# ScalarE slot order in a fused attention kernel: pair copy and exponentials ahead of the counts and the normalisation

## The edit

The two counts of the first half of a slot (j=2 of head n+2, j=0 of head n+3) and the normalisation move from the start of ScalarE's slot to behind the exponentials of head n-4. Count j=1 of head n+3 then follows them directly. No instruction is added or taken away, and no other engine's order is touched.

```diff
                     for n in slots(own, older):
-                        for head, j in (counts_in(n, 0) if own else []):
-                            count(head, j)
-                        norms(n)
                         if own and n % G == 0 and 0 <= n - G < HEADS:
                             h0 = n % H - G if n % H else H - G
                             copy(qT[MAX_ROW:MAX_ROW + 2, (n - G) // H % 2, h0:h0 + G, :],
...
                             copy(o_part[:, :], full()[:, 0:P])
                         if own and 0 <= n - LAG < HEADS:
                             exps(n - LAG)
+                        for head, j in (counts_in(n, 0) if own else []):
+                            count(head, j)
+                        norms(n)
                         for head, j in (counts_in(n, 1) if own else []):
                             count(head, j)
```

## The program it belongs to

```python
attn = jax.nn.softmax(scores, axis=-1)
kk = max(1, math.ceil(EPS2 * N))             # 50 of 1024
vals, _ = jax.lax.top_k(attn, kk)
thresh = vals[..., -1:]
mask = (attn >= thresh).astype(attn.dtype)
masked = attn * mask
attn = masked / jnp.maximum(masked.sum(-1, keepdims=True), 1e-09)
out = jnp.einsum('bihk,bjhd->bihd', attn, v)  # indices shortened
```

## Baseline

| what | before |
| --- | --- |
| median time of 3 runs | 4387.65 us |
| profiled execution, its own time | 4390.08 us |
| span of its trace | 4388.3 us |
| TensorE (PE) busy | 3341.1 us (76%) |
| VectorE (DVE) busy | 3318.2 us (76%) |
| ScalarE (ACT) busy | 2507.3 us (57%) |
| GpSimd (POOL) busy | 1515.3 us (35%) |
| mean granted clock of TensorE | 0.716 |

### One profiled run, no edit

How to read it: one execution, slowest core, us unless ns; L and a number is a source line. 1 busy time by engine, 2 the same in 40 slices (tenths; PEclk the granted TensorE clock), 3 DMA queues, 4 the chain that set the end, 5 groups by cost and what they waited for, 6 DMA issues and landing times. The chain is left out here.

```text
span 4388.3 us, 72054 instructions
## 1 busy us (share of the span) xinstructions
PE 3341.1 (76%) x23376; PEld 2601.4 (59%) x23376; DVE 3318.2 (76%) x9003; ACT 2507.3 (57%) x5468; POOL 1515.3 (35%) x3759
## 2 busy tenths in 40 slices
PE   2378887778667888877767888778776788877787
PEld 1256665656555666655655666656554566656566
DVE  5977788895587887889378778888828877888861
ACT  1266667665256666676326666666623666676652
POOL 2254434431244443333114444433212544334310
PEclk8577777677767777776767777677776677776777
DMA  3000000000000000000000000000000000000000
GB/s 106 1 1 4 4 4 4 1 2 5 3 4 1 4 4 4 4 2 1 5 3 4 4 4 1 4 4 3 2 6 3 1 4 4 4 4 1 2 2 3
DMA packets 23915, 24.89 MB, mean 6 GB/s; under 512 B 6278, under 2 KB 22679, under 8 KB 23450
## 3 DMA queue, kind: packets, MB, share of 16 engines
q1 hardware_dynamic: 13198, 12.11, 1.0%
q10 hardware_dynamic: 10252, 7.38, 0.6%
HBM read 15.30 MB, written 4.19 MB: 4 GB/s over the span
## 5 line engine op out<-in xcount | busy, mean ns | idle before, releaser
L931 ACT ACTIVATE signs<-scores,limit 128x256 bf16<-128x256 f32 (+6 forms) x896 | 743.4, 830 | 249.4 <-POOL limit L1082 100.0
L1260 DVE MAX8 tops<-rest 128x8 f32<-128x256 f32 (+6 forms) x896 | 741.7, 828 | 31.4 <-DVE rest L1253 0.3
L939 ACT ACTIVATE probs<-ring 128x512 f32<-128x512 f32 (+3 forms) x768 | 373.6, 486 | 367.4 <-PE ring L690 337.2
L1082 POOL TENSOR_SCALAR limit<-sums,step_size,limit 128x1 f32<-128x1 f32 x448 | 191.6, 428 | 1093.7 <-ACT signs L931 1093.7
L689 PE MATMUL ring<-qT,kT 128*128 128x128 bf16 x2304 | 421.6, 263 | 165.5 <-issue 108.3
L810 PE MATMUL ring<-xgT,w 128*128 128x128 f32 x2048 | 435.9, 345 | 46.7 <-ACT o_part L888 44.1
L1209 DVE TENSOR_SCALAR_CACHE_REDUCE scores<-sring 128x512 f32<-128x512 f32 (+3 forms) x768 | 401.0, 544 | 41.0 <-PE sring L663 37.6
L690 PE MATMUL ring<-identb,drop 128*128 128x128 bf16 x2304 | 424.6, 264 | 0.0
L689 PEld LDWEIGHTS ring<-qT,kT 128*128 128x128 bf16 x2304 | 280.6, 122 | 238.0 <-issue 211.6
L931 ACT ACTIVATE signs<-scores,first_limit 128x256 bf16<-128x256 f32 (+6 forms) x448 | 371.1, 828 | 64.6 <-DVE scores L1209 14.5
L1253 DVE SCALAR_TENSOR_TENSOR rest<-scores,limit 128x256 f32<-128x256 f32 (+6 forms) x448 | 395.7, 883 | 10.3
(11 more groups left out here) (200 smaller groups left out, 7484.2 us busy)
## 6 DMA issues: line engine op xcount, KB each, us to landing
w<-in_W ACTq DMA_DIRECT2D x2, 2048.0 KB, 11.0
X<-in_x SPq DMA_DIRECT2D x32, 128.0 KB, 2.0
out<-X SPq DMA_DIRECT2D x32, 128.0 KB, 1.7
down_rows<-in_W_con ACTq DMA_DIRECT2D x1, 1024.0 KB, 5.9
up_rows<-in_W_expT SPq DMA_DIRECT2D x1, 1024.0 KB, 11.8
w_qkv<-in_WqkvT SPq DMA_DIRECT2D x1, 768.0 KB
down_tree<-in_down_tree ACTq DMA_DIRECT2D x1, 512.0 KB
up_tree<-in_up_tree SPq DMA_DIRECT2D x1, 512.0 KB
```

Source lines behind the costliest of these rows:

```text
L931: nc.scalar.activation(signs[:, 0:width], scores[:, n % NS, 0:width], ACT.Sign, bias=at, scale=-1.0, accum_out=sums[:, n % NR, j:j + 1]).t ...
L939: nc.scalar.activation(probs[:, ex[0] % NP, 0:cw], ps[:, 0:cw], ACT.Exp, scale=1.0 / SCALE)\
L1260: nc.vector.max(tops[:, i:i + 8], left).then_inc(s["dve_step"], 1)
```

## Forecast, written ahead of the run

The prediction took TensorE and VectorE to lead in turn, with ScalarE mattering only where one waits for it. Minus 70 plus 100 gave about 30 us slower: 4420 us, range 4330 to 4520.

## Timing with the edit

Change in run time: -0.79%.

The changed kernel takes 4361.71 us (median of 5 runs, 4348.97 to 4368.12), beside 4396.51 us for the kernel before in the same comparison (5 runs). The ratio is 0.9921, with a 95% interval of 0.9897 to 0.9945: the change is a gain of 0.8%, not the loss that was forecast.

What follows compares the result with a forecast made beforehand.

Steps and rivals of the forecast that it cites:

- What bounds the kernel: TensorE and VectorE, each busy 76% of the span, lead in turn; ScalarE, busy 57%, matters only where one waits.
- The gain side: On ScalarE, exponentials and the pair's copy no longer stand behind two counts and a scale wait: 60 to 80 us gained.
- The cost side: 128 turned normalisations reach TensorE about 1 us later where it has little else: some 100 us, part hidden by VectorE.
- A reading of one row: In the wide tile, a ScalarE count of 1.15 us was done long before a wait of 7.34 us.
- The sum: Over the whole kernel, minus 70 plus 100: about 30 us slower; chance of slower by over 0.2% was 0.56.
- The strongest way to the other side: VectorE hides nearly all later normalisation, earlier exponentials free ring banks sooner: 4330 us; chance of faster by over 0.2%, 0.32.

## Afterwards

### Why the prediction was wrong

The forecast was 30 us slower, near 4420 us; measured was 0.8% faster, 4361.71 us beside 4396.51 us for the kernel before. The main cause is this: in the slot where the experts' first half and a feed-forward normalisation meet (slot 10 of each tile), TensorE in the four wide tiles of every batch had to wait 2.6 to 3.0 us for the PSUM bank of the values' pair, whose copy stood on ScalarE behind two counts and a normalisation. Behind that wait the 32 expert blocks took 9.6 to 11.0 us, for the most part at half clock, instead of 6.5 us at full clock. The new order copies the pair first, so the waits went in all 16 places and the half clock in 15: 44 us of waiting and 58 us of slower matmuls (166 us for the 16 stretches before, 108 us after). Used in that slot alone, the new order gave 4302.73 us, 2.0% below the kernel before. Used in all other slots only, it gave 4395.66 us beside 4391.33 us, no gain.

The points of the prediction, one by one:

- *What bounds the kernel.* That TensorE and VectorE lead in turn and ScalarE counts only where one waits for it was right. The gain is exactly such a place: ScalarE is busy for 57%, and the place of one 0.25 us copy in its order decides over 6 us.
- *The gain side: exponentials and the pair's copy come earlier, 60 to 80 us.* This is the step that failed. It was sized from the waits for exponentials ahead of the values' matmuls, 124 us, which did fall to 33 us. The row with the price was another, TensorE's 44.1 us of waiting, 16 times, for the pair's copy ahead of the experts. And a wait costs more than its own length if the matmuls behind it run at the lower clock; the sum had no term for that, and it was the larger part, 58 us beside 44 us. Counted in the time that VectorE takes for each head, the gains were -118 us: -91 us at head 12, -27 us at heads 5 and 13.
- *The cost side: 128 normalised rows, each about 1 us later for TensorE, about 100 us, part of it hidden.* The wait was forecast well and its cost was not. TensorE's wait for those rows grew by 117 us, from 149.8 to 266.4 us, but the heads of VectorE behind it lost only some 18 us. The total of the losses, about +95 us, came near the forecast by luck: 36 us of it are at head 7, 30 of them through a path that the prediction did not have (the middle one of a head's three counts comes later, GpSimd's next chain of work starts behind the limit it sets after that count, and TensorE waits for GpSimd's last value, 77.5 us instead of 11.2 us), and 25 us at head 10, through the Gelus, which it named as later but gave no price. The wait of the middle count for GpSimd's new limit grew from 90.0 to 403.7 us, as it said, while the wait of the last count for its limit shrank from 100.0 to 5.1 us.
- *A reading of one row.* In a wide tile a count of 1.15 us was said to be done long before ScalarE's wait of 7.34 us for the pair. It ended right ahead of that wait, which began at 1996.28, and so 7.3 us or so before the pair's copy; the argument does not suffer.
- *The sum.* Minus 70 plus 100 should have been minus 118 plus 95. An error of 48 us in one term turned the sign.
- *The strongest way to the other side.* It had VectorE hide nearly all of the later normalisation while the ring's banks come free sooner, at 4330 us. Both happened in large part: 115 us more of waiting for rows cost some 18 us, and the bank that came free sooner gave the gain. The time stayed above 4330 us with 61 us lost at heads 7 and 10; where the new order was used in slot 10 alone they lost 4 us together, and the time was 4302.73 us.

The idle stretch was tested by itself: with the changed order and only a TensorE wait of 3.0 to 3.4 us put ahead of the experts in those 16 places, all 16 stretches went from 6.5 us (one of them 11.0 us already) to 10.4 to 11.0 us, and the kernel to 4418.52 us. The Trainium skill, in "TensorE: Matmul & The Clock Gate", Part 1, says that a gate sets TensorE's clock by how busy it has been of late, and names two states, 1.2 GHz when idle and 2.4 GHz when busy. By that rule a wait ahead of a long run of matmuls can cost more than its length, and the traces agree: granted clock 1.00 in the 6.4 us stretch without a wait ahead of it, 0.54 on average in that of 10.2 us behind a wait of 2.68 us.

What stays open: how much of the gain at head 13 belongs to which of the slots behind slot 10, and how much of the losses at heads 7 and 10 belongs to the counts and how much to the normalisation. With only the normalisation moved, head 7 lost 18.2 us, half of its loss, and head 10 lost 5.1 us; no run moved the counts alone, and the paths of these losses are read from traces and not tested.

### What to carry to other kernels

Price an order of work slot by slot, not for all slots at once: one reordering was worth -2.0% in one slot of sixteen and gave back more than half of that in the others. When two engines share a short ring of banks, look for the copy that frees the bank ahead of the longest run of matmuls and put it first there; counts and normalisations can follow there. Elsewhere ask who stands behind the result that is moved back: here a later count held up GpSimd, which had 5.2 us of other work behind it, and through GpSimd TensorE. The growth of a wait is not yet a loss: 117 us more of TensorE's waiting for rows cost some 18 us. A wait of TensorE is priced with the matmuls behind it: read the granted clock of that stretch in the same look.

### What the runs showed of the hardware

An idle stretch of TensorE of 2.1 to 3.4 us ahead of the experts in the wide tiles was followed by half clock every time it was there: 16 of 16 in the kernel before, 16 of 16 with slot 10 in the old order alone, 12 of 12 with only the normalisation moved, 16 of 16 with the wait put back. The four stretches behind 1.0 us of idle kept the full clock (6.4 us). In the one stretch of the changed kernel that took 11.0 us with no wait directly ahead of it, TensorE had been idle for 2.42 us a little earlier.

That holds for this place and is no rule for the whole kernel. Seven times in the changed kernel TensorE was idle for 2.2 to 2.5 us and kept the full clock through the 6.4 us behind it. One of them, in windows of the idle time and of the matmuls that follow (PE busy with its instructions, PEclk, DMA share, GB/s):

```profile
997.50:1000.00 2.50, 0.00 (x0) 1.00 0.00 0
1000.00:1004.60 4.60, 4.26 (x25) 1.00 0.02 5
```

And the first half of the experts of each batch's last tile took 10.9 to 11.0 us in every one of the six kernels; the granted clock had been 0.50 in the 6 us before it too.

What surprised was the size: 2.6 to 3.0 us of waiting came with 3.9 us more of matmul time on average (166 us for 16 stretches where 103 us would do), and so more than doubled its price. The mean granted clock of a whole run is a poor guide to the time: 0.738 went with 4302.73 us and 0.737 with 4395.66 us.
